# Plain gather passes: ScalarE reads a second column of rows, VectorE makes the one-hot matrices

### What is the reference?

```python
agg = jax.ops.segment_sum(x[src], dst, num_segments=N)             # layer 2, 256 columns
...
out = jax.ops.segment_sum(h[src] * norm[:, None], dst, n)          # layer 3, _gcn_conv, 64 columns
```

### What was edited?

ScalarE leaves the one-hot matrices, the placing copies and the window copies of the plain passes to VectorE, which makes a half chunk's one-hot matrices with one comparison in place of ScalarE's seven squares and one Relu. ScalarE runs the row-by-row reading that SyncE runs, for the last column of every fourth chunk from chunk 7 on (12 chunks a pass). The names of those rows are a second list in DRAM, written once beside the first. The attention passes keep their work as it was. The diff, cut to its core:

```diff
-HELP_EVERY, HELP_SLOT = 4, 1
-HELP_FIRST = HELP_EVERY + HELP_SLOT
-HELPED = range(HELP_FIRST, NC - 1, HELP_EVERY)
+HELP_EVERY, HELP_SLOTS = 4, (1, 3)
+HELPED = [range(HELP_EVERY + s, NC - 1, HELP_EVERY) for s in HELP_SLOTS]
 HELP_LOAD = 16
...
-        sp.dma_start(dram_view(g.help_dram, 0, [[P, len(HELPED)], [1, P], [1, 1]]), dram_view(src, HELP_FIRST * CH + J - 1, [[HELP_EVERY * CH, len(HELPED)], [J, P], [1, 1]]), allow_slow_non_contiguous=True).then_inc(self.help_in, 16)
+        for names, chunks in zip(g.help_dram, HELPED):
+            sp.dma_start(dram_view(names, 0, [[P, len(chunks)], [1, P], [1, 1]]), dram_view(src, chunks.start * CH + J - 1, [[HELP_EVERY * CH, len(chunks)], [J, P], [1, 1]]),
+                         allow_slow_non_contiguous=True).then_inc(self.help_in, 16)
...
-        helped = HELPED if H != 8 else range(0)
-        if helped:
-            handed = ph.sem("handed")
-            help_in = [ph.sem(f"help_in{b}") for b in range(2)]
-            help_idx = ph.sb("help_idx", [1, 2, P], I32)
-            stage = ph.sb("stage", [P, 2, width + H])
-            staged = [ph.sem(f"staged{b}") for b in range(2)]
+        helpers = 2 if not H else 1 if H == 4 else 0
+        helped = HELPED[0:helpers]
+        any_helped = [c for chunks in helped for c in chunks]
+        stage = [ph.sb(f"stage{w}", [P, 2, width + H]) for w in range(helpers)]
+        help_idx = [ph.sb(f"help_idx{w}", [1, 2, P], I32) for w in range(helpers)]
+        handed = [ph.sem(f"handed{w}") for w in range(helpers)]
+        help_in, staged = ([[ph.sem(f"{n}{w}{b}") for b in range(2)] for w in range(helpers)] for n in ("help_in", "staged"))
...
+            w = HELP_SLOTS.index(s) if s in HELP_SLOTS[0:helpers] else None
+            if w is None:
                 eng.wait_ge(got[s], c_uses(c, s, 16 * J))
+            elif isinstance(c, int):
+                eng.wait_ge(got[s], sum(16 * (J - 1 if k in helped[w] else J) for k in range(s, c + 1, R)))
+                if c in helped[w]:
+                    eng.wait_ge(handed[w], 16 * (helped[w].index(c) + 1))
             else:
                 eng.wait_ge(got[s], 16 * J + 16 * (J - 1) // R * (c - s))
-                eng.wait_ge(handed, 16 // R * (c - s))
+                eng.wait_ge(handed[w], 16 // R * (c - s))
...
+        class Helper:
+
+            def __init__(self, eng, engine, w):
+                self.eng, self.engine, self.w, self.slot, self.n = eng, engine, w, HELP_SLOTS[w], len(helped[w])
+
+            def names(self, q, b):
+                self.eng.dma_start(help_idx[self.w][:, b, :], g.help_dram[self.w][:, bass.ds(q * P, P)]).then_inc(help_in[self.w][b], 16)
+
+            def begin(self, q, b, last):
+                self.eng.wait_ge(help_in[self.w][b], 16 * ((q - b) // 2 + 1))
+                self.eng.nop(nofuse=True)
+                if not last:
+                    self.names(q + 1, 1 - b)
+
+            def fetch(self, b, half):
+                for r in range(half * (P // 2), (half + 1) * (P // 2), HELP_LOAD):
+                    ids = registers(nc, self.engine, help_idx[self.w][0:1, b, r:r + HELP_LOAD], N_NODES - 1, waited=False)
+                    for k in range(HELP_LOAD):
+                        self.eng.dma_start(stage[self.w][r + k:r + k + 1, b, :], table[bass.ds(ids[k], 1), 0:width + H]).then_inc(staged[self.w][b], 16)
+
+            def hand(self, q, b):
+                self.eng.wait_ge(staged[self.w][b], 16 * P * ((q - b) // 2 + 1))
+                self.eng.wait_ge(used, 2 * (R * q + self.slot) + 4)
+                self.eng.dma_start(rows[:, self.slot, J - 1, 0:width + H], stage[self.w][:, b, :]).then_inc(handed[self.w], 16)
+
+            def all_turns(self, turn):
+                turn(0, 0)
+                with self.eng.Fori(0, (self.n - 2) // 2) as i:
+                    turn(2 * i + 1, 1)
+                    turn(2 * i + 2, 0)
+                for q in range(1 + (self.n - 2) // 2 * 2, self.n):
+                    turn(q, q % 2, q == self.n - 1)
...
+                if helpers:
+                    helper = Helper(sp, SPE, 0)
+                    helper.names(0, 0)
...
+                def turn(q, b, last=False):
+                    first = isinstance(q, int) and q == 0
+                    helper.begin(q, b, last)
+                    helper.fetch(b, 0)
                     if H:
-                        for b in range(2 * len(helped) - 1, NC // B - 2):
+                        sides(0, 0) if first else sides(2 * q - 1, 1)
+                    helper.fetch(b, 1)
+                    if H and not first:
+                        sides(2 * q, 0)
+                    helper.hand(q, b)
...
-                    for j in range(J - 1 if c in helped else J):
+                    for j in range(J - 1 if c in any_helped else J):
...
+                def hots(c, half):
+                    dv.wait_ge(used, 2 * c + half + 1)
+                    js = slice(half * HALF, (half + 1) * HALF)
+                    V.tensor_tensor(hot[:, js, :], g.iota[:, :].unsqueeze(1).to_broadcast([P, HALF, P]),
+                                    g.near[:, bass.ds(c * J + half * HALF, HALF)].unsqueeze(2).to_broadcast([P, HALF, P]), ALU.is_equal).then_inc(halves, 1)
+
+                def place(c, s):
+                    if not (isinstance(c, int) and c < 2):
+                        dv.wait_ge(shifted, c - 1)
+                    dv.nop(nofuse=True)
+                    at, = registers(nc, DVE, g.chunk_info[0:1, bass.ds(c, 1), 3:4].rearrange("p a k -> p (a k)"), P, waited=False)
+                    V.tensor_copy(moved[:, s % 2, :], g.slide[:, bass.ds(at, 2 * P)]).then_inc(placed, 1)
+
+                def copy_win(c):
+                    dv.wait_ge(used, 2 * c + 4)
+                    if not first_of(c):
+                        dv.wait_ge(shifted, c)
+                    V.tensor_copy(win[:, :], p_win[:, 0:W]).then_inc(copied, 1)
+
+                def plain_turn(c, k):
+                    s = k % R
+                    hots(c, 1)
+                    dv.nop(nofuse=True)
+                    tile_before, tile, more = info(DVE, c, 0, 3)
+                    if not first_of(c):
+                        add(c - 1, tile_before)
+                    further(c, tile, more)
+                    dv.nop(nofuse=True)
+                    if not last_of(c):
+                        place(c + 1, s + 1)
+                        hots(c + 1, 0)
+                    copy_win(c)
...
+                else:
+                    place(0, 0)
+                    hots(0, 0)
+                turns(dv, turn if H else plain_turn)
...
+                    helper = Helper(ac, ACTE, 1)
+
+                    def fetch_column(q, b, last=False):
+                        helper.begin(q, b, last)
+                        helper.fetch(b, 0)
+                        helper.fetch(b, 1)
+                        helper.hand(q, b)
+                    helper.names(0, 0)
+                    helper.all_turns(fetch_column)
```

More of the change, by code:

```diff
@@ L188, in store @@
         sp.wait_ge(self.s_in, 48)
-        sp.wait_ge(self.help_in, 16)
+        sp.wait_ge(self.help_in, 16 * len(HELPED))
         sp.wait_ge(self.stored, 16)
@@ L404, in setup @@
     g.dst_blocks = dr("dst_blocks", [P * NC, J])
-    g.help_dram = dr("help_dram", [1, len(HELPED) * P], I32)
+    g.help_dram = [dr(f"help_dram{s}", [1, len(chunks) * P], I32) for s, chunks in zip(HELP_SLOTS, HELPED)]
     g.filled = nc.alloc_semaphore("filled")
@@ L889, in gather_pass @@
         got = [ph.sem(f"got{s}") for s in range(R)]
-        helped = HELPED if H != 8 else range(0)
-        if helped:
-            handed = ph.sem("handed")
-            help_in = [ph.sem(f"help_in{b}") for b in range(2)]
-            help_idx = ph.sb("help_idx", [1, 2, P], I32)
-            stage = ph.sb("stage", [P, 2, width + H])
-            staged = [ph.sem(f"staged{b}") for b in range(2)]
+        helpers = 2 if not H else 1 if H == 4 else 0
[5 more added lines that the diff above has]
+        help_in, staged = ([[ph.sem(f"{n}{w}{b}") for b in range(2)] for w in range(helpers)] for n in ("help_in", "staged"))
         if H:
-            B = R if H == 4 and not helped else R // 2
+            B = R // 2
             inj = ph.sb("inj", [P, 2, B, J, Q])
@@ L940, in landed @@
         def landed(eng, c, s):
-            if not helped or s != HELP_SLOT or isinstance(c, int) and c < HELP_FIRST:
+            w = HELP_SLOTS.index(s) if s in HELP_SLOTS[0:helpers] else None
+            if w is None:
                 eng.wait_ge(got[s], c_uses(c, s, 16 * J))
+            elif isinstance(c, int):
+                eng.wait_ge(got[s], sum(16 * (J - 1 if k in helped[w] else J) for k in range(s, c + 1, R)))
+                if c in helped[w]:
+                    eng.wait_ge(handed[w], 16 * (helped[w].index(c) + 1))
@@ L955, in load @@
                                  g.resets_dram[chunks, :, :].rearrange("(o c) a p -> o (c a p)", o=1).to_broadcast([Q, B * 2 * P])).then_inc(side[s], 16)
```

(33 more changed lines are left out.)

### Where does the old version spend its time?

How to read it: one execution, slowest core, us unless ns; L and a number is a source line. 1 busy time by engine, 2 the same in 40 slices (tenths; PEclk the granted TensorE clock), 3 DMA queues, 4 the chain that set the end, 5 groups by cost and what they waited for, 6 DMA issues and landing times. The chain is left out here.

```text
span 7919.4 us, 115948 instructions
## 1 busy us (share of the span) xinstructions
PE 5157.7 (65%) x22196; PEld 4061.3 (51%) x22197; DVE 3609.7 (46%) x8810; ACT 3195.4 (40%) x8284; POOL 4682.5 (59%) x4875
## 2 busy tenths in 40 slices
PE   2689867777645555779734344566677566676796
PEld 2566544454434444579734344345456345455795
DVE  7634467777820000453500000466666566667533
ACT  2533244444343433333333333244444344444432
POOL 5032277777567777125277777677774777773253
PEclk9779977777777777779755555577778777777698
DMA  2432144444233333222311111344443344442324
GB/s 61 176 78 83 48 120 117 115 117 116 83 100 108 109 109 108 66 78 70 100 28 28 28 28 26 91 115 115 115 114 83 103 115 115 114 114 66 106 69 137
DMA packets 417887, 726.44 MB, mean 92 GB/s; under 512 B 129365, under 2 KB 278315, under 8 KB 414167
## 3 DMA queue, kind: packets, MB, share of 16 engines
q0 software_dynamic: 208256, 503.58, 23.6%
q1 hardware_dynamic: 202475, 208.74, 8.5%
q10 hardware_dynamic: 6508, 8.01, 0.3%
HBM read 596.63 MB, written 123.54 MB: 91 GB/s over the span
## 5 line engine op out<-in xcount | busy, mean ns | idle before, releaser
L1017 POOL DMA_INDIRECT g_rows<-table,src_idx x2326 | 2218.0, 954 | 710.0 <-issue 709.4
L1292 PE MATMUL g_p_win<-g_rows,g_hot 128*128 128x264 f32 (+1 forms) x4704 | 1502.2, 477 | 44.5 <-issue 41.4
L1292 PEld LDWEIGHTS g_p_win<-g_rows,g_hot 128*128 128x128 f32 x4704 | 1069.1, 238 | 305.3 <-issue 94.0
L1182 ACT ACTIVATE g_hot<-iota,near 128x128 f32<-128x128 f32 x2352 | 720.7, 386 | 411.7 <-PE g_p_win L1292 375.7
L1017 POOL DMA_INDIRECT g2p_rows<-rows,src_idx x771 | 736.3, 955 | 235.2 <-issue 235.2
L1017 POOL DMA_INDIRECT gcnp_rows<-table,src_idx x771 | 734.8, 953 | 235.5 <-issue 235.5
L1098 DVE TENSOR_TENSOR g_rows<-g_rows,g_p_w 128x1792 f32<-128x1792 f32 x336 | 679.0, 2021 | 27.0 <-ACT g_rows L1210 2.7
L1201 ACT ACTIVATE g_resets_f<-fwd_reset 128x112 f32 (+3 forms) x168 | 54.8, 326 | 1176.1 <-DVE g_b L1069 1061.3
L1249 PE MATMUL g_p_turn<-slide,g_a 128*8 128x128 f32 (+1 forms) x168 | 59.0, 351 | 715.6 <-DVE g_a L1057 715.6
L1105 DVE TENSOR_TENSOR agg<-agg,g2p_p_out 128x256 f32 x112 | 42.1, 417 | 943.3 <-PE g2p_p_out L1254 943.3
L1105 DVE TENSOR_TENSOR agg<-agg,gcnp_p_out 128x64 f32 x112 | 20.3, 221 | 957.0 <-PE gcnp_p_out L1254 957.0
(11 more groups left out here) (831 smaller groups left out, 10986.2 us busy)
## 6 DMA issues: line engine op xcount, KB each, us to landing
g_stage<-table SPq DMA_DIRECT2D x3328, 1.0 KB
g_rows<-table,src_idx POOLq DMA_INDIRECT x2326
g2p_stage<-rows SPq DMA_DIRECT2D x1664, 1.0 KB
gcnp_stage<-table SPq DMA_DIRECT2D x1664, 0.2 KB
back<-agg SPq DMA_DIRECT2D x7, 1792.0 KB, 34.9
rows<-r_row SPq DMA_DIRECT2D x98, 128.0 KB, 3.0
gcn_row_in<-back SPq DMA_DIRECT2D x14, 896.0 KB, 7.3
c_row<-back SPq DMA_DIRECT2D x14, 896.0 KB, 13.5
```

The costliest lines, as they stand in the source:

```text
L1017: gp.indirect_dma_start(rows[:, s, j, 0:width + H], None, table, bass.IndirectOffsetOnAxis(g.src_idx[:, at:at + 1], 0)).then_inc(got[s], 16)
L1182: last = nc.scalar.activation(hot[:, j, :], g.iota[:, :], ACT.Square, scale=-1.0, bias=g.near[:, bass.ds(c * J + j, 1)])
L1292: last = nc.tensor.matmul(p_win[:, 0:W], hot[:, j, :], rows[:, s, j, :], start=(j == 0), stop=(j == J - 1))
```

### How long did it take before?

| what | value |
|---|---|
| time, median of 3 runs | 7913.96 us (7913.86 to 7914.26) |
| the profiled execution's own time | 7921.19 us |
| its span | 7919.4 us |
| granted TensorE clock over the span, share of full speed | 0.743 |
| first to last gather of `g2p` issued | 2239.3 to 3209.2 us of the span |
| GpSimd busy, share of the span | 59% |
| ScalarE busy, share of the span | 40% |

### What did the forecast say?

The prediction took GpSimd's gathers to bound the plain passes. From 7914 us before, it took off a saving of 30 us, less a few microseconds at the passes' ends and for the second list: 7886 us, range 7878 to 8000.

### What happened to the run time?

Change in run time: +0.78%.

The changed kernel takes 7978.62 us in the median of 4 runs (7975.33 to 7980.69), against 7914.11 us before (4 runs beside them): a ratio of 1.0078, with an interval of 1.0066 to 1.009. It is slower by 64.5 us.

A forecast was written before the change was run, and what follows sets the result against it.

The forecast's parts named there:

- What set the pace: Plain passes: GpSimd issues 771 gathers back to back at 1.26 us each, about 970 us of a pass of some 980.
- What the removed gathers are worth: GpSimd in the plain passes: 12 fewer gathers in each pass save 24 x 1.26 = 30 us.
- ScalarE and VectorE lie off that path: Plain passes: VectorE's new work, some 4 us per chunk of 17.5, is hidden by TensorE's wait and costs no time.
- The two row streams: Helpers in plain passes: SyncE keeps 0.49 us a row beside ScalarE, 67.7 us a hand-over against GpSimd's turn of 68.0.
- the strongest way to slower: Helpers' row reads hinder each other: at 0.6 us a row each pass ends 105 us later, 8124 us; slower overall 0.26.

### Why the prediction failed, and where it held

**What set the pace: held.** It said that GpSimd's gathers, back to back at 1.26 us, make the length of a plain pass. They did, before and after; that is why every delay of a gather showed in the time.

**What the removed gathers are worth: held.** It said 24 x 1.26 = 30 us. With the comparison's first operand moved to PSUM and nothing else altered, the changed kernel took 7882.9 us against 7911.5 for the kernel before: 28.6 us less.

**"ScalarE and VectorE lie off that path": failed, and this is the main cause.** The prediction gave VectorE some 4 us of new work per chunk of 17.5 us and took it as hidden behind TensorE's wait. The length was about right (one comparison, which makes half a chunk's one-hot matrices, took 1.09 us, where 1.0 was estimated), and TensorE's wait did hide it from TensorE. But it was not hidden from GpSimd. Of the 192 gathers that started while VectorE compared two SBUF tensors, 172 were held: they ended 0.82 to 0.84 us after the comparison's end and so lost up to 0.9 us each. That cost 47 us in one pass and 39 in the other, 86 us against the 30 saved: a loss of 56 us in the two passes, of the 64.5 us by which the median rose. Moving the comparison's first operand to PSUM, and nothing else, brought the mean gather back to 0.95 us and the time to 7882.9 us. With the comparison left in SBUF and ScalarE's reading taken out, the delay stayed: 7995.3 us, and 80 us of excess in the gathers.

The section "Who interferes with whom" of the page "SBUF — State Buffer" of the Trainium skill says that a VectorE instruction with two SBUF inputs contends with a GpSimd instruction that reads SBUF, and that the order of issue decides which of the two is blocked. The trace agrees where the comparison starts first: the gather took 1.42 us in place of 0.95. Where the gather starts first, the trace shows no block: the 172 comparisons that started during a gather took 1.08 to 1.11 us, as long as the others. The same section tells of a probe in which a two-tensor operation did not stall GpSimd's DMAs. The gathers here, which take their row numbers from a list in SBUF, were stalled, and the measurement decides.

The profile before held a warning that was easy to read the wrong way. From 1069 to 2100 us of the span, which holds the first attention pass, VectorE is busy for 739 of 1031 us, and the gathers of the attention passes still take 0.954 us in the mean. It looks as if VectorE cannot disturb a gather. But the long operation there, 2.02 us for 1792 columns, takes one operand from PSUM, and the comparison that the change adds does not. The prediction took that row for the comparison's length and did not ask where its operands lie.

**The two row streams: held.** The prediction saw the strongest way to slower in SyncE's and ScalarE's row reads hindering each other, at 8124 us, and expected that they would not. In the kernel with the PSUM operand SyncE issued 81 rows in 40.1 us with ScalarE's 85 beside it, against 81 in 40.0 before the change, and it handed a column over every 67.7 us, just inside GpSimd's turn of 68.0. So the change was slower by another way than the one that was named. That 7978.6 us still lies within the stated 7878 to 8000 is luck: the prediction had no term for a held gather.

### What carries over to other kernels?

Moving work to an idle engine is free only if its operands don't stand in the way of the engine that sets the pace: look at where each operand lives, not only at how long the operation is. When VectorE is to work beside GpSimd's gathers, try putting one of two tensor operands in PSUM; here one copy per pass turned a loss of 64.5 us into a gain of 28.6. Where the operands must stay in SBUF, short operations cost less: seven one-tensor comparisons in place of each comparison of two tensors took 7894.1 us (one execution). And when a group's mean rises while its median stays, look for the few held instructions in the timeline and ask what had started before each of them.

### What did the runs show of the hardware?

The hold is one of order. In the changed kernel a gather that started before VectorE's comparison of two SBUF tensors took 0.95 us, and the comparison beside it still took 1.09. One that started 0.49 us into a comparison took 1.42.

It is not bound to two tensors, but it was seen only where every tensor operand lay in SBUF. With seven one-tensor comparisons of 0.28 us in place of each comparison of two tensors, 115 gathers were held, by 0.13 us at most. A copy of 0.29 us that started 0.08 us before a gather stretched it to 1.04 us. With one tensor operand in PSUM no hold was seen. With the comparison's first operand there, none of the 204 gathers that started during a comparison took more than 0.956 us; and in the kernel before, 247 gathers that started during the attention passes' operation of 2.02 us, and overlapped nothing else of VectorE, took 0.953 in the mean.

A copy of 256 columns from SBUF to SBUF on VectorE is also held in its turn. One that started 0.52 us into a gather took 0.55 us in place of 0.29, and ended 0.12 us after the gather did.

SyncE's stream of 1 KB rows, one every 0.49 us, was not slowed by ScalarE's, one every 0.47: 81 and 85 rows in the same 40.1 us, against 81 of SyncE in 40.0 us in the kernel before, where ScalarE reads no rows. ScalarE's rate without SyncE's stream was not measured.
